# A new order of the engines' call lists, x loaded with one DMA a sequence, and the identity made on GpSimd

### Which function is being tuned?

```python
x = x + 0.5 * ffn(layernorm(x))          # layer 0
x = x + mamba(layernorm(x))              # layer 1
x = x + 0.5 * ffn(layernorm(x))          # layer 2, same weights as layer 0

def ffn(x):                              # two experts, both computed for every token
    top = argmax(x @ Wg.T)
    out0 = gelu(x @ W0a.T + b0a) @ W0b.T + b0b
    out1 = relu(x @ W1a.T + b1a) @ W1b.T + b1b
    return where(top == 0, out0, out1)

def mamba(x):                            # 256 tokens, 8 heads of 64, state of 16
    gate, xBC, dt = split(x @ W_in)
    xBC = silu(causal_conv(xBC, conv_w, taps=4) + conv_b)
    dt = softplus(dt + dt_bias); dA = exp(-dt * exp(A_log))
    y = scan(h = h * dA + dt * x * B; y = h . C) + D_skip * x
    y = y * silu(gate)
    return (y * rsqrt(mean(y * y) + eps) * norm_w) @ W_out
```

### What was edited?

The lists of calls of all five engines and the fills of the PSUM banks are put into another order. Three things are also changed in the operations: x comes with one DMA a sequence (256 KB) where it came with one a tile (128 KB each); the identity matrix, loaded by a DMA before, is made on GpSimd by a select over a tile of ones; and the copy of it that the scans read is made early on ScalarE's list. The tile of ones is now set near the start. Arithmetic and the number of all other operations stay.

```diff
+            g.memset(ones_rows[:, :].bitcast(F32), 1.0).then_inc(ones_rows_set, 1)
...
+            g.wait_ge(ones_rows_set, 1)
+            g.affine_select(ident, ones_rows[:, :].bitcast(F32), [[-1, P]], ALU.is_equal, 0.0, base=0,
+                            channel_multiplier=1).then_inc(ident_set, 1)
...
-        def sp_x(sp, n):
-            sp.dma_start(X[:, n, :], xv[n]).then_inc(s_x[n], 16)
-
-        def sp_identity(sp):
-            sp.dma_start(cst[:, 0:P], ident_in).then_inc(s_id, 16)
+        def sp_x(sp, s):
+            sp.dma_start(X[:, s * TPS:(s + 1) * TPS, :], xv[s]).then_inc(s_x[s], 16)
...
             sp_x(sp, 0)
-            sp_x(sp, 1)
-            sp_identity(sp)
             sp_wa(sp, 0)
             sp_params(sp)
             sp_wa(sp, 1)
-            sp_x(sp, 2)
-            sp_x(sp, 3)
+            sp_x(sp, 1)
             sp_wa(sp, 2)
             sp_wa(sp, 3)
```

VectorE's list while the first sequence's dt is made (before, then after):

```diff
             dve_dt_raw(v, 0)
+            dve_tap(v, 0, 0, 3)
             dve_dt_abs(v, 0)
-            dve_tap(v, 0, 0, 3)
+            dve_tap(v, 0, 1, 1)
             dve_dt_step(v, 0, 0)
             dve_dt_step(v, 0, 1)
+            dve_masks(v, 1)
             dve_dt_step(v, 0, 2)
+            dve_tap(v, 0, 1, 2)
+            dve_dt_step(v, 0, 3)
+            dve_tap(v, 0, 1, 3)
+            dve_dt_step(v, 0, 4)
+            dve_tap(v, 0, 2, 1)
+            dve_dt_step(v, 0, 5)
+            dve_half(v, 1, 0)
+            dve_dt_step(v, 0, 6)
+            dve_dt_step(v, 0, 7)
             dve_half(v, 1, 1)
...
-            dve_tap(v, 0, 2, 1)
-            dve_tap(v, 0, 2, 2)
             dve_tap(v, 0, 3, 1)
```

and around the second sequence's, where the steps are spread further and start later (after):

```diff
+            dve_state(v, 0)
             dve_dt_raw(v, 1)
...
+            dve_dt_step(v, 1, 3)
+            dve_gated(v, 0, 1)
+            dve_dt_step(v, 1, 4)
+            dve_tap(v, 1, 3, 2)
+            dve_dt_step(v, 1, 5)
+            dve_tap(v, 1, 2, 3)
+            dve_mean_square(v, 0, 0)
+            dve_tap(v, 1, 3, 3)
...
+            dve_xdt(v, 1, 1)
             dve_normed(v, 4)
+            dve_xdt(v, 1, 0)
```

At the end of VectorE's list `dve_add(v, 2, 0)` now stands behind `hidden_lo(v, 3, 3)`, while SyncE still stores the four tiles in the order 0, 1, 2, 3. On TensorE's list the four products of the hidden layer of the last feed-forward now stand together:

```diff
             pe_first(pe, 3, 0)
             pe_first(pe, 3, 1)
             pe_first(pe, 3, 2)
+            pe_first(pe, 3, 3)
             pe_second(pe, 3, 1, 0)
-            pe_first(pe, 3, 3)
             pe_second(pe, 3, 0, 0)
```

More of the change, by code:

```diff
@@ L119, with macaron @@
                                                        (W_G + 2, NWT))]
-def macaron(nc, x, ident_in, wa, params, wg, bout, wb, win, consts, wout, out):
+def macaron(nc, x, wa, params, wg, bout, wb, win, consts, wout, out):
     ctx = ExitStack()
@@ L236, in emptied @@
             eng.wait_ge(free[b], before + 1)
-        s_x = [sem(f"x_in{n}") for n in range(NTILE)]
+        s_x = [sem(f"x_in{s}") for s in range(NSEQ)]
         s_wa = [sem(f"wa_in{p}") for p in range(NPAIR)]
@@ L242, in macaron @@
         s_wi = [sem(f"wi_in{n}") for n in range(len(WI_LOADS))]
-        s_wo, s_prm, s_id, s_cst, s_bo, s_wg, s_out = (sem(n) for n in (
-            "wo_in", "params_in", "identity_in", "consts_in", "biases_in", "gate_in", "stored"))
+        s_wo, s_prm, s_cst, s_bo, s_wg, s_out = (sem(n) for n in (
+            "wo_in", "params_in", "consts_in", "biases_in", "gate_in", "stored"))
         wa_split, wi_split = ([sem(f"{w}_{part}_done") for part in ("hi", "lo")] for w in ("wa", "wi"))
         wb_hi_done, wb_lo_done = sem("wb_hi_done"), [sem(f"wb_lo{e}_done") for e in range(NEXP)]
-        ones_set, gate_row_set, ident4_set, wo_scaled = (sem(n) for n in (
-            "ones_set", "gate_row_set", "ident4_set", "wo_scaled"))
+        ones_set, ones_rows_set, ident_set, gate_row_set, ident4_set, wo_scaled = (sem(n) for n in (
+            "ones_set", "ones_rows_set", "ident_set", "gate_row_set", "ident4_set", "wo_scaled"))
         bias_cleared, bias_hi_done, bias_set = (sem(n) for n in ("bias_cleared", "bias_hi_done", "bias_set"))
@@ L351, in act_ident4 @@
         def act_ident4(a):
-            a.wait_ge(s_id, 16)
+            a.wait_ge(ident_set, 1)
             a.activation(ident4.rearrange("p (h n) -> p h n", h=4), ident.unsqueeze(1).broadcast_to([P, 4, P]),
@@ L372, in dve_stats @@
             if layer == 0:
-                v.wait_ge(s_x[s * TPS + t], 16)
+                v.wait_ge(s_x[s], 16)
             elif layer == 1:
@@ L432, in pe_turn @@
             if n == 0:
-                pe.wait_ge(s_id, 16)
+                pe.wait_ge(ident_set, 1)
             for t in range(TPS):
@@ L528, in pe_second @@
                 dst, done = fill(pe, "L2", j, t, e)
-                pe.wait_ge(bias_cleared, 2)
+                pe.wait_ge(ones_rows_set, 1)
                 pe.wait_ge(bias_set, 1)
@@ L546, in dve_half @@
             if j < NSEQ:
-                v.wait_ge(s_x[j * TPS + t], 16)
+                v.wait_ge(s_x[j], 16)
             else:
@@ L1041, in _ @@
         def _(pe):
-            for n in range(0, 28):
+            for n in range(0, 26):
                 pe_warm(pe, n)
             pe_turn(pe, 0)
-            for n in range(28, 40):
+            for n in range(26, 40):
                 pe_warm(pe, n)
@@ L1049, in _ @@
             pe_first(pe, 0, 2)
+            pe_turn(pe, 1)
             pe_gate_rows(pe)
-            pe_turn(pe, 1)
             pe_first(pe, 0, 3)
-            pe_first(pe, 1, 2)
             pe_first(pe, 1, 1)
@@ L1057, in _ @@
             pe_second(pe, 0, 0, 0)
+            pe_second(pe, 0, 0, 2)
+            pe_second(pe, 0, 0, 1)
             pe_second(pe, 0, 1, 1)
-            pe_second(pe, 0, 0, 1)
-            pe_second(pe, 0, 0, 2)
             pe_second(pe, 0, 0, 3)
@@ L1063, in _ @@
             pe_second(pe, 0, 1, 3)
+            pe_first(pe, 1, 2)
             pe_first(pe, 1, 3)
-            pe_second(pe, 1, 0, 0)
-            pe_second(pe, 1, 0, 1)
             pe_turn(pe, 2)
             pe_second(pe, 1, 1, 0)
+            pe_second(pe, 1, 1, 1)
             pe_bcdt(pe, 0)
@@ L1071, in _ @@
             pe_dt(pe, 0)
-            pe_second(pe, 1, 1, 1)
+            pe_second(pe, 1, 0, 0)
             pe_second(pe, 1, 0, 2)
+            pe_second(pe, 1, 0, 1)
             pe_second(pe, 1, 1, 2)
@@ L1086, in _ @@
             pe_bcdt(pe, 1)
+            pe_decay(pe, 0, 1, 1)
+            pe_decay(pe, 0, 1, 0)
+            pe_cpt(pe, 0)
+            pe_pair(pe, 1, 'X', 0)
             pe_px(pe, 0, 1)
             pe_px(pe, 0, 0)
+            pe_pair(pe, 1, 'X', 1)
+            pe_state(pe, 0)
             pe_dt(pe, 1)
-            pe_decay(pe, 0, 1, 1)
-            pe_pair(pe, 1, 'X', 1)
-            pe_pair(pe, 1, 'X', 0)
             pe_y(pe, 0, 0)
-            pe_cpt(pe, 0)
-            pe_state(pe, 0)
+            pe_y(pe, 0, 1)
+            pe_out(pe, 0, 0)
+            pe_ms(pe, 0, 0)
             pe_pair(pe, 1, 'G', 0)
-            pe_y(pe, 0, 1)
             pe_pair(pe, 1, 'G', 1)
-            pe_ms(pe, 0, 0)
-            pe_out(pe, 0, 0)
             pe_ms(pe, 0, 1)
             pe_out(pe, 0, 1)
+            pe_px(pe, 1, 0)
+            pe_px(pe, 1, 1)
+            pe_sums(pe, 1)
             pe_bc(pe, 1)
+            pe_decay(pe, 1, 0, 1)
             pe_decay(pe, 1, 1, 0)
+            pe_turn(pe, 4)
             pe_decay(pe, 1, 0, 0)
-            pe_sums(pe, 1)
-            pe_decay(pe, 1, 0, 1)
+            pe_cpt(pe, 1)
             pe_decay(pe, 1, 1, 1)
-            pe_turn(pe, 4)
-            pe_px(pe, 1, 1)
-            pe_px(pe, 1, 0)
+            pe_state(pe, 1)
             pe_first(pe, 2, 0)
+            pe_first(pe, 2, 2)
             pe_first(pe, 2, 1)
-            pe_first(pe, 2, 2)
             pe_y(pe, 1, 0)
-            pe_state(pe, 1)
-            pe_cpt(pe, 1)
-            pe_first(pe, 2, 3)
             pe_y(pe, 1, 1)
             pe_out(pe, 1, 0)
-            pe_second(pe, 2, 0, 0)
+            pe_first(pe, 2, 3)
             pe_ms(pe, 1, 0)
@@ L1125, in _ @@
             pe_second(pe, 2, 1, 0)
+            pe_second(pe, 2, 1, 1)
+            pe_second(pe, 2, 0, 0)
             pe_second(pe, 2, 0, 2)
+            pe_second(pe, 2, 0, 1)
             pe_second(pe, 2, 1, 2)
+            pe_turn(pe, 5)
+            pe_second(pe, 2, 0, 3)
             pe_second(pe, 2, 1, 3)
[L1129 to L1132, removed]
             pe_first(pe, 3, 0)
@@ L1151, in _ @@
             act_wa_hi(a, 1)
+            act_ident4(a)
             act_wa_hi(a, 2)
             act_hidden(a, 0, 0)
-            act_hidden_hi(a, 0, 0)
             act_wa_hi(a, 3)
             act_bias_hi(a)
-            act_hidden(a, 0, 1)
-            act_gate_rows(a)
+            act_hidden_hi(a, 0, 0)
+            act_wb_hi(a, 0)
+            act_wb_hi(a, 1)
             act_xt_hi(a, 1)
[L1160 to L1167, removed]
             act_wb_hi(a, 2)
             act_wb_hi(a, 3)
+            act_hidden(a, 0, 1)
+            act_hidden(a, 0, 2)
+            act_hidden_hi(a, 0, 1)
+            act_hidden_hi(a, 0, 2)
+            act_gate_rows(a)
+            act_hidden(a, 0, 3)
+            act_hidden_hi(a, 0, 3)
```

(184 more changed lines are left out.)

29 lines of the change are left out of this document (3 added, 26 removed), and 31 rows, old and new, of the table PSUM_FILLS.

### What did one profiled run look like?

The page is one execution under the profiler, slowest core; times in us unless marked ns, Lnnn a source line. Parts: engine busy times, 40 slices in busy tenths (PEclk is TensorE's granted clock), DMA queues, the critical chain, the costliest instruction groups (busy, mean ns, idle before and its releaser), DMA issues.

```text
span 102.7 us, 2201 instructions; the slowest of 8 cores (101.5 to 102.7 us)
## 1 busy us (share of the span) xinstructions
PE 97.1 (95%) x772; PEld 87.5 (85%) x772; DVE 76.8 (75%) x204; ACT 65.0 (63%) x127; POOL 38.8 (38%) x52
## 2 busy tenths in 40 slices
PE   5998799999999999999999999999999999999990
PEld 4786689999999999799977977899868999999980
DVE  0557579937964899999979799999997386932561
ACT  5032699998994533999569569889675501176600
POOL 6200020079638601997382162396423622000000
PEclk9999999999999999999999999999999999999999
DMA  2499999400000000000000000000000000010013
GB/s 64 96 277 302 328 284 291 162 3 0 3 3 6 0 0 0 0 0 0 6 0 0 0 10 0 0 0 0 3 6 0 0 0 0 6 51 0 0 51 102
DMA packets 3040, 5.28 MB, mean 51 GB/s; under 512 B 467, under 2 KB 1747, under 8 KB 3030
## 3 DMA queue, kind: packets, MB, share of 16 engines
q1 hardware_dynamic: 3030, 5.15, 16.7%
HBM read 4.62 MB, written 0.52 MB: 50 GB/s over the span
## 4 chain that ended last, share of the span: by engine, by line
PE 68%; DVE 13%; DMA 7%; issue 5%; SPq 3%; ACT 1%; DVEq 0%
PE bank L266 48%; DMA stage_ab<-in_wa 7%; DVE acc L616 6%; PE bank L893 4%; PE bank L943 4%; PE bank L437 3%; PE bank L531 2%; PE bank L889 2%; PE bank L820 2%; SPq L972 2%; DVE X L560 1%; PE bank L783 1%; SPq L982 1%; DVE st L378 1%; PE bank L854 1%
## 5 line engine op out<-in xcount | busy, mean ns | idle before, releaser
L266 PE MATMUL bank<-wb_hi,hid_hi 128*128 128x256 f32 x64 | 18.2, 284 | 0.0
L266 PE MATMUL bank<-xt_hi,wa_hi 128*128 128x256 f32 x64 | 17.0, 287 | 1.2 <-DVE wa_lo L299 1.1
L266 PE MATMUL bank<-wb_lo,hid_hi 128*128 128x256 f32 x64 | 17.9, 280 | 0.0
L266 PE MATMUL bank<-wb_hi,hid_lo 128*128 128x256 f32 x64 | 17.9, 279 | 0.0
L266 PE MATMUL bank<-xt_hi,wa_lo 128*128 128x256 f32 x64 | 16.5, 280 | 0.0
L499 ACT ACTIVATE hidf<-bank,prm 128x256 f32<-128x256 f32 x32 | 13.2, 468 | 4.0 <-PE bank L266 3.7
L616 DVE SCALAR_TENSOR_TENSOR acc<-bank,prm,acc 128x255 f32<-128x255 f32 (+5 forms) x30 | 13.6, 473 | 1.0 <-ACT acc L600 0.8
L512 DVE TENSOR_TENSOR hid_lo<-hidf,hid_hi 128x512 fp32r<-128x512 f32 x14 | 10.3, 761 | 5.3 <-ACT hid_hi L506 5.3
L266 PEld LDWEIGHTS bank<-xt_hi,wa_hi 128*128 128x128 f32 x64 | 12.1, 188 | 1.9 <-ACT hidf L499 0.9
L266 PE MATMUL bank<-xt_lo,wa_hi 128*128 128x256 f32 x64 | 12.9, 282 | 0.0
L266 PEld LDWEIGHTS bank<-wb_hi,hid_hi 128*128 128x128 f32 x64 | 12.0, 188 | 0.1
(11 more groups left out here) (129 smaller groups left out, 221.4 us busy)
## 6 DMA issues: line engine op xcount, KB each, us to landing
stage_ab<-in_wa SPq DMA_DIRECT2D x4, 256.0 KB, 6.1
stage_ab<-in_wb SPq DMA_DIRECT2D x2, 512.0 KB, 7.7
stage_io<-in_win SPq DMA_DIRECT2D x1, 640.0 KB, 10.3
X<-in_x SPq DMA_DIRECT2D x4, 128.0 KB, 3.9
stage_io<-in_win SPq DMA_DIRECT2D x2, 256.0 KB, 11.0
stage_io<-in_wout SPq DMA_DIRECT2D x1, 512.0 KB, 11.6
out<-X SPq DMA_DIRECT2D x4, 128.0 KB, 1.7
cst<-in_cst SPq DMA_DIRECT2D x1, 192.5 KB, 11.0
```

The source lines that it names most:

```text
L266: ins = pe.matmul(dst, lhs(a, k), rhs(b, k), start=begin and n == 0, stop=end and n == len(passes) - 1)
```

### How fast was the old version?

| what | us |
|---|---|
| median of 3 timed runs | 104.58 |
| their range | 104.4 to 113.87 |
| the profiled execution's own time | 104.46 |
| its span on the slowest core | 102.7 |
| spans of the 8 cores | 101.5 to 102.7 |
| busy in the span: TensorE (its weight loads) | 97.1 (87.5) |
| busy: VectorE, ScalarE, GpSimd | 76.8, 65.0, 38.8 |

### What was predicted before the run?

First-layer weights bound the start, VectorE the middle, TensorE the rest from 66.32 us. Terms: 1.0 - 0.2 + 1.0 + 0.3 - 0.2 = 1.9 us off, giving 102.6 us, range 100.9 to 104.6 us.

### Faster or slower?

New time over old: 0.9864, so faster.

| | before | after |
|---|---|---|
| median, us | 104.54 (8 runs) | 103.07 (8 runs) |
| range | 104.4 to 113.87 | 102.94 to 103.36 |
| ratio to before | | 0.9864 (95% interval 0.9849 to 0.9879) |
| spans of the cores | 101.5 to 102.7 | 100.4 to 101.4 |

The kernel became 1.4% faster (1.5 us), which lies within 2%.

What follows compares the result with a forecast made beforehand.

Steps and rivals of the forecast that it cites:

- the start: First-layer weight loads: third block starts about 1.4 us sooner, 1.0 us of it gained, less 0.2 us for x.
- VectorE's middle: Middle of the kernel, led by VectorE: 1.0 us from gaps and waits for Y, plus 0.3 us net at third norm.
- the end: Tail: the first tile's store waits for a late sum and the others queue behind it, 0.2 us lost.
- the larger chance: Whole kernel: within 2% was given 0.48, faster by over 2% 0.45, slower by over 2% 0.07.
- The minus term: Kernel start: first-sequence x in one piece may delay the first norm by 0.2 us.
- The middle, 1.0 us for filled gaps: VectorE's middle: gaps between dependent small dt steps and waits for Y can be won, 1.0 us for both sequences.
- The 0.3 us of the second sequence: Ahead of the norm at 66.32 us: one 0.7 us dt product more, TensorE's transposes done earlier, 0.3 us net gain.
- Which engine bounds the middle: Middle stretch: VectorE leads, busy for 9.83 of the 10 us from 60 to 70 us, with taps on the chain.

### Why the prediction of 102.6 us held, and which of its steps did not

The prediction summed 0.8 us from the start, 1.3 us from VectorE's middle and 0.2 us lost at the end, 1.9 us in all. The kernel gained 1.5 us (104.54 to 103.07 us), inside the range of 100.9 to 104.6 us and on the side that was given the larger chance, within 2%. The start came out as summed. The middle did not, and a gain ahead of it that the prediction had not named stood in its place, so that the sum came near is in part luck.

**The main cause.** Two changes of about equal weight. The start alone, put into the old order, gave a ratio of 0.9932; the new order alone, with the old start, gave 0.9924; together 0.9864. The start gains because three issues, two of them of x, no longer stand ahead of the third weight block; with x's two put back its gain was gone (0.992). The order's gain lies ahead of the first sequence's dt (the chain of small operations in the mixing layer): from the fourth weight block's product to the first VectorE operation of dt it takes 18.56 us where it took 19.37. From there to the end of the last sum the two kernels need nearly the same, 65.74 and 65.87 us (medians over the cores). That the order's gain lies there is measured; what brings it is read from the lists and traces and only in part tested.

**The start, 1.0 us for earlier weights less 0.2 for x in one piece.** The third weight block was issued 1.26 us sooner, not 1.4. The sum of 0.8 was right: 0.7 us was measured with the start alone (0.68% of 104.29 us, interval 0.4 to 1.0 us). The minus term was not borne out. Comparing the slowest core of each profile, the first product is later, at 8.78 us where it was 8.20; over all eight cores its median is sooner, 8.45 against 8.84. With x loaded by one DMA a tile again, and so with two more issues, the ratio was 0.992 and not 0.9864: x in one piece is not a price but some 0.5% of the gain.

**The middle, 1.0 us for filled gaps.** This step failed: from dt's first operation to the fifth norm's transposes the kernel gained 0.06 us. The gaps were indeed filled. VectorE's two waits for y, the output of the scan, are gone; before they were

```profile
52.98 0.69 DVE L905 TENSOR_TENSOR yg<-bank,stage_io 128x512 f32<-128x512 f32 x1 [0.73 <-PE bank L893]
57.09 0.69 DVE L905 TENSOR_TENSOR yg<-bank,stage_io 128x512 f32<-128x512 f32 x1 [0.50 <-PE bank L893]
```

Busy time of the engines over this stretch (first the stretch and its length, then TensorE, its weight loads, VectorE, ScalarE, GpSimd) on the slowest core before:

```profile
34.69:66.32 31.63, 31.02 (x251) 27.09 (x252) 29.74 (x90) 23.09 (x43) 14.98 (x19) 1.00 0.00 1
```

and after:

```profile
33.09:64.66 31.57, 30.79 (x258) 27.96 (x258) 30.42 (x96) 23.75 (x45) 14.92 (x19) 1.00 0.01 1
```

VectorE's idle time fell from 1.89 to 1.15 us, and its busy time rose by 0.68 us, as the new list has more work in the same stretch (96 operations where there were 90, with the 0.7 us product with dt and the first part of a combination among them). Still VectorE itself came out ahead: the first half of the fifth norm was normalised 31.1 us after dt's first operation, where it took 31.5 (medians). The transposes did not follow it, because another engine now held them. Before, TensorE had nothing left ahead of them and the transposes (L437) waited for VectorE's normalised tile (xn):

```profile
65.11 1.07 PE L783 MATMUL bank<-cst,dec 128*128 128x128 f32 x8
65.77 0.73 DVE L425 TENSOR_SCALAR xn<-X,mv,rstd 128x256 f32<-128x256 f32 x2
66.32 0.67 PE L437 MATMUL bank<-cst,xn 128*128 128x128 f32 x4
```

After, the tile was there and TensorE was still at the products ahead of the transposes (L440):

```profile
63.76 1.06 PE L786 MATMUL bank<-cst,dec 128*128 128x128 f32 x8
63.85 0.74 DVE L428 TENSOR_SCALAR xn<-X,mv,rstd 128x256 f32<-128x256 f32 x2 [0.21 <-POOL rstd L398]
64.66 0.60 PE L440 MATMUL bank<-cst,xn 128*128 128x128 f32 x4
```

All eight cores agree: before, the first transpose began 0.41 us behind the start of the matmul ahead of it and 0.14 us behind the end of the tile's normalisation; after, 0.11 us behind the matmul, the step at which matmuls follow each other there, and 0.39 to 0.53 us behind the normalisation. TensorE had been busy for 31.02 of the 31.63 us before, so filling VectorE's gaps could win some 0.6 us at most, by an estimate from this row.

Where the first sequence's taps stand among dt's small steps made no difference: six of them put back gave a ratio of 0.9872, against 0.9864, and the same stretches.

**What the prediction did not see** is the gain ahead of dt, 0.81 us. TensorE sets this stretch: it is busy for 19.38 of 19.38 us before and 18.55 of 18.56 after. Both lists have the same first-layer products and the first sequence's eight second-layer products there; of the second sequence's second-layer products the old list has three ahead of dt's product and the new one two. One of them takes 0.83 us with its bias (0.71 and 0.12 us in the chain), which is the size of the gain. With one such product put back ahead of dt, dt came 0.66 us later, the fifth norm's transposes 0.44 us later, and the ratio was 0.993. That run also made TensorE wait 0.52 us behind dt's product, so it shows that the place of this product counts, but not by which way. By the fourth block's product the fifth norm's transposes start 0.89 us sooner in the changed kernel; VectorE's part in that comes from the earlier dt (0.81 us) and its shorter stretch (0.4 us), and TensorE, which then holds the transposes, takes the rest back. Two runs that moved ScalarE's silu of B and C isolated nothing of it, since they also moved or added loads of its function table.

**The 0.3 us of the second sequence**, for a product with dt of 0.7 us more ahead of the norm at 66.32 us against transposes that TensorE has done by then, can't be told apart from the term above: both lie in the stretch that gained 0.06 us. The product with dt cost nothing visible, as VectorE still had to wait 0.21 us for GpSimd behind it. That TensorE has its transposes done sooner is no gain here, since they now stand ahead of the norm's on the engine that holds those up. From the fifth norm to the sixth it was 19.68 us where it was 19.82.

**The end, 0.2 us lost by stores queueing.** The size was right and the place was not. The last sum comes 0.18 us later after the sixth norm (14.59 us against 14.41), which is ahead of the last store; no run isolates what in the new list does it. The four stores do lie close together now, where the first was issued at some 90 us before:

```profile
97.17 2.20 SPq L1008 DMA_DIRECT2D out<-X  x4
```

But none queues: the last is issued within 0.03 us of its sum in both kernels. From the last sum to the end of the span it is 2.33 us where it was 2.15 (medians), and other kernels with the new order have 2.12 to 2.29, so no loss there is shown.

**Which engine bounds the middle** was read rightly as VectorE for the kernel before: at the fifth norm TensorE waited for it. For the kernel after it is wrong, as TensorE holds the transposes there, by 0.4 us. VectorE is near: with one of its sums moved ahead of the operations that fill the sum's wait for y, it stood idle for 1.47 us, TensorE then waited 1.84 us for an operand that VectorE made later, and the stretch became some 1.6 us longer. By the Trainium skill, Perfetto Trace Analysis, section Identifying the Most-Contended Engine, matmul busy time is no good measure of how close TensorE is to its peak, since its instructions are pipelined, and the busy share of weight loads is one to use. That share is 97% in the stretch ahead of dt (18.06 of 18.56 us), and in this one 86% before (27.09 of 31.63 us) and 89% after (27.96 of 31.57 us). TensorE sets the first and holds the end of the last, so in this trace a share of 89% does not mean that the engine has time to spare; what an operation waited for decides that.

### What carries over to other kernels?

Filled gaps on the engine that bounds a stretch shorten it only as far as the next engine allows: compare how late each operand and each engine was at the operation that ends the stretch, before and after. Add up busy time as well, since an order that fills gaps can also bring more work into the stretch. On an engine with fixed lists, ask first what stands ahead of the operation with which a long bound stretch begins. When a delay on one engine is paid in full, look whether another engine waited for it before calling the first the bound. A start bound by loads is to be judged by all cores or by timed runs, since the slowest cores of two profiles can show the reverse of the median.

### What did the runs show of the hardware?

- A switch of ScalarE's function table took 1.28 us each time. With the two silus of B and C (0.8 us) moved past an exponential, the stretches behind were some 2.2 us longer: the order put a load for the decays' exponential onto the path, and TensorE waited 1.09 us for it. With them moved ahead in the old order there were 11 loads where there had been 9, and the kernel took 1.5% longer. The Trainium skill, ScalarE: Activation LUTs, section What ACT_TABLE_LOAD costs, has 1283 ns for the load and some 1380 ns for a drain with it. The load agrees. No drain shows in these traces: an activation ended at 45.38 us, the load ran from 45.40 to 46.68, and the next activation began at 46.69.
- x of a sequence in two DMAs of 128 KB let the first product start at 8.55 to 8.84 us (medians over the cores, three kernels), one DMA of 256 KB at 8.29 to 8.58 us (seven kernels, one profile each). The latest core was at 9.06 to 9.50 us with two and at 8.61 to 9.08 with one. The larger piece was no later; the kernels with two also have at least one issue more ahead of the first weight block.
- Once the loads are in, most stretches repeat from core to core within a few hundredths of a microsecond (22.07 to 22.13 us from the fourth to the fifth norm before, 21.96 to 21.97 after), so a single profile resolves differences of 0.1 us there. Not all do: from the fifth to the sixth norm after it was 19.45 to 19.75 us.
